# Four Strassen pairs instead of three in the second layer, and part of their adds on GpSimd

**Trace summary.** One profiled execution on the slowest core, in us unless ns is written; L12 is line 12 of the kernel. 1 busy time (PEld: TensorE's weight loads), 2 busy tenths in 40 slices (PEclk: granted clock), 3 DMA queues, 4 the chain that ended last, 5 costly groups with the idle time before them and its releaser, 6 DMA issues.

```text
span 370.1 us, 4495 instructions; the slowest of 8 cores (368.5 to 370.1 us)
## 1 busy us (share of the span) xinstructions
PE 347.0 (94%) x1527; PEld 286.9 (78%) x1527; DVE 317.9 (86%) x555; ACT 224.2 (61%) x342; POOL 85.7 (23%) x65
## 2 busy tenths in 40 slices
PE   0098999999999999999999999999999999999996
PEld 0087878888888888888888888888888888888885
DVE  1579888899999999999378879999999999789952
ACT  0849877665678555444535376777764776486532
POOL 0041815000006980005473324300030001400000
DMA  7999999100000000000000003333063303630093
GB/s 202 304 327 286 329 286 281 31 0 0 3 0 1 2 0 1 2 0 1 2 0 0 2 0 119 110 113 115 2 220 120 115 0 134 208 114 0 2 317 137
DMA packets 19175, 35.95 MB, mean 97 GB/s; under 512 B 1616, under 2 KB 1872, under 8 KB 19152
## 3 DMA queue, kind: packets, MB, share of 16 engines
q1 hardware_dynamic: 19152, 35.66, 30.4%
HBM read 18.88 MB, written 16.78 MB: 96 GB/s over the span
## 4 chain that ended last, share of the span: by engine, by line
PE 85%; SPq 7%; DMA 3%; ACT 2%; DVE 1%; issue 1%; ACTq 0%
PE acc L530 28%; PE acc L532 28%; PE acc L531 28%; SPq L405 6%; DMA ring<-x 3%; ACT unused_terms L562 1%; ACT more_sums L637 1%; DVE input_stats L807 0%; SPq L411 0%; PE acc L545 0%; PE acc L544 0%; PE acc L543 0%; DVE x_parts L957 0%; ACT acc L798 0%; DVE per_channel L841 0%
## 5 line engine op out<-in xcount | busy, mean ns | idle before, releaser
L530 PE MATMUL acc<-x_parts,w_lo 128*128 128x512 f32 x436 | 169.8, 389 | 1.5 <-ACT early_sums L637 1.0
L532 PE MATMUL acc<-x_parts,w_hi 128*128 128x512 f32 x436 | 169.6, 389 | 0.0
L531 PE MATMUL acc<-x_parts,w_hi 128*128 128x512 f32 x436 | 169.6, 389 | 0.0
L583 ACT ACTIVATE x_parts<-ring,moments 128x512 fp32r<-128x512 f32 x94 | 65.2, 720 | 52.2 <-PE acc L532 38.9
L530 PEld LDWEIGHTS acc<-x_parts,w_lo 128*128 128x128 f32 x436 | 81.9, 188 | 19.1 <-DVE x_parts L957 2.3
L957 DVE SCALAR_TENSOR_TENSOR x_parts<-ring,moments,x_parts 128x512 fp32r<-128x512 f32 x104 | 86.6, 865 | 10.8 <-ACT x_parts L583 7.8
L532 PEld LDWEIGHTS acc<-x_parts,w_hi 128*128 128x128 f32 x436 | 81.9, 188 | 17.1
L531 PEld LDWEIGHTS acc<-x_parts,w_hi 128*128 128x128 f32 x436 | 81.9, 188 | 17.0
L653 ACT ACTIVATE acc<-acc,bias 128x512 f32<-128x512 f32 x63 | 40.5, 657 | 15.4 <-PE acc L532 15.0
L964 DVE TENSOR_TENSOR ring<-ring,acc 128x512 f32<-128x512 f32 x63 | 40.7, 681 | 9.5 <-ACT acc L653 9.5
L815 DVE BATCH_NORM_STATS2 sum_stats<-ring 128x6 f32<-128x512 f32 x64 | 40.6, 681 | 4.0 <-POOL ring L447 4.0
(11 more groups left out here) (89 smaller groups left out, 315.1 us busy)
## 6 DMA issues: line engine op xcount, KB each, us to landing
ring<-x SPq DMA_DIRECT2D x64, 256.0 KB, 11.9
out<-ring SPq DMA_DIRECT2D x15, 1024.0 KB, 5.0
w_raw<-w SPq DMA_DIRECT2D x8, 256.0 KB, 11.4
out<-ring SPq DMA_DIRECT2D x3, 256.0 KB, 2.0
out<-ring SPq DMA_DIRECT2D x2, 128.0 KB, 1.7
bias<-b SPq DMA_DIRECT2D x1, 4.0 KB, 12.5
```

Source lines behind the costliest of these rows:

```text
L530: pe.matmul(bank, w_of(u, k, o, 1), x_hi(s), start=opens(u, k), stop=False)
L531: pe.matmul(bank, w_of(u, k, o, 0), x_lo(s), start=False, stop=False)
L532: pe.matmul(bank, w_of(u, k, o, 0), x_hi(s), start=False, stop=closes(u, k)).then_inc(steps_done, 1)
L583: act.activation(x_hi(slots[u, k]), ring[:, k, chunk_of(u)], ACT.Identity, bias=moments[:, k, 0, 0:1]).then_inc(hi_ready, 1)
```

**Starting point.**

| | before |
|---|---|
| median of 3 runs, slowest core | 372.23 us |
| the profiled execution's own time | 371.9 us |
| its span on the slowest core (all cores 368.5 to 370.1 us) | 370.1 us |
| PE busy (share of the span) | 347.0 us (94%) |
| DVE busy | 317.9 us (86%) |
| ACT busy | 224.2 us (61%) |
| POOL busy | 85.7 us (23%) |
| granted TensorE clock | 1.0 on all cores (0.999 on one) |

**Computes.**

```python
# x: (8, 64, 128, 512); per layer: W (512, 512), b (512,)
def _gn(v, G=32, eps=1e-5):
    B_, H_, W_, C_ = v.shape
    g = v.reshape(B_, H_, W_, G, C_ // G)
    m = jnp.mean(g, axis=(1, 2, 4), keepdims=True)
    s = jnp.var(g, axis=(1, 2, 4), keepdims=True)
    return ((g - m) / jnp.sqrt(s + eps)).reshape(v.shape)

x = x + jnp.tanh(jnp.einsum('btsd,do->btso', _gn(x), L0_W) + L0_b)
x = x + jnp.tanh(jnp.einsum('btsd,do->btso', _gn(x), L1_W) + L1_b)
```

**Modification.** The pairs become (19,20), (22,23), (25,26), (28,29), so that one plain unit lies between two pairs in place of two. The mixtures t3 and t2 of every pair but the first are made at the start of that plain unit. Of a pair's eight residual adds, the four late ones (outputs 2 and 3 of its first unit, 0 and 1 of its second) go from VectorE to GpSimd, which makes the next pair's t1 ahead of them. GpSimd starts the mixtures of the weights some steps earlier.

```diff
-SHARED = (20, 24, 28)
+SHARED = (19, 22, 25, 28)
...
-        def by_pool(u):
-            return u in POOL_UNITS
+        def by_pool(u, o):
+            return u in POOL_UNITS or (u in SHARED and o >= 2) or (u - 1 in SHARED and o < 2)
...
@@ SyncE, the stores
-                    sp.wait_ge(*sum_made(u, 1 if u - 1 in SHARED else KT - 1))
+                    sp.wait_ge(*sum_made(u, KT - 1))
+                    if shared(u):
+                        sp.wait_ge(*sum_made(u, 1))
...
@@ GpSimd
-            pool.wait_ge(steps_done, step_count[CHUNKS, KT - 1, KT - 1])
+            pool.wait_ge(steps_done, step_count[CHUNKS + 1, KT - 2, 0])
...
-            for u in SHARED:
-                pool.wait_ge(steps_done, step_count[u - 2, KT - 1, 0])
-                if pair(u):
-                    pool.wait_ge(*sum_made(SHARED[pair(u) - 1], 1))
+            pool.wait_ge(steps_done, step_count[SHARED[0] - 2, KT - 1, 0])
+
+            def make_t1(u):
+
                 for j in range(2):
+                    if pair(u):
+                        pool.wait_ge(*sum_made(SHARED[pair(u) - 1], j))
                     pool.tensor_tensor(t1[:, j], ring[:, j, chunk_of(u + 1)], ring[:, j, chunk_of(u)], ALU.subtract)\
                         .then_inc(t1_ready, 1)
+
+            make_t1(SHARED[0])
+            for u in SHARED:
+                if u != SHARED[-1]:
+                    make_t1(SHARED[pair(u) + 1])
+                for output in ((u, 2), (u, 3), (u + 1, 0), (u + 1, 1)):
+                    add(*output)
...
@@ ScalarE, the loop over halves
+                if u + 1 in SHARED[1:]:
+                    scale_x22(u + 1)
...
-                    if u + 2 in SHARED:
+                    if u + 2 == SHARED[0]:
                         scale_x22(u + 2)
...
@@ VectorE, the loop over halves
-                last = [(u - 2, 2), (u - 2, 3), (u - 1, 0), (u - 1, 1)] if u - 2 in SHARED else [(u - 1, o) for o in range(KT)]
+                last = [] if u - 2 in SHARED else [(u - 1, o) for o in range(KT)]
+                if u + 1 in SHARED[1:]:
+                    make_t(u + 1, "t3")
+                    make_t(u + 1, "t2")
...
-                    if u + 1 in SHARED:
+                    if u + 1 == SHARED[0]:
                         make_t(u + 1, "t2")
...
-                    if u + 2 in SHARED:
+                    if u + 2 == SHARED[0]:
                         make_t(u + 2, "t3")
```

More of the change, by code:

```diff
@@ L239, in shared @@
             return u in SHARED or u - 1 in SHARED
-        def by_pool(u):
-            return u in POOL_UNITS
-        pool_outputs = [output for output in outputs if by_pool(output[0])]
-        dve_outputs = [output for output in outputs if not by_pool(output[0])]
+        def by_pool(u, o):
+            return u in POOL_UNITS or (u in SHARED and o >= 2) or (u - 1 in SHARED and o < 2)
+        pool_outputs = [output for output in outputs if by_pool(*output)]
+        dve_outputs = [output for output in outputs if not by_pool(*output)]
         def sum_made(u, o):
-            if by_pool(u):
+            if by_pool(u, o):
                 return pool_added, pool_outputs.index((u, o)) + 1
```

**After the run.** New time over old: 1.010, so slower.

The changed kernel takes 375.95 us (median of 4 runs, 375.56 to 376.09) against 372.27 us of before measured with it, a ratio of 1.010 with a 95% interval of 1.0083 to 1.0118: 3.7 us slower.

A forecast was written before the change was run, and what follows sets the result against it. TensorE was taken to bound the second layer, with VectorE almost fully busy; 7 us of period waits plus 1 us at the first pair less 2.7 us gained gave 5.3 us slower, 377.5 us, range 369.4 to 386 us.

The forecast's parts named there:

- The gain of 12 matmuls: TensorE, second layer: a fourth Strassen pair removes 12 matmuls of 0.2267 us, 2.7 us, the whole possible gain.
- VectorE's own work of 28.9 us per period: One pair plus one plain unit: 20 longer and 26 shorter VectorE operations, 28.9 us against TensorE's 29.9 us.
- The hold-ups by GpSimd: Six GpSimd operations per period cost VectorE 3.3 us, so TensorE waits 2.3 us in each of three periods, 7 us.
- The price of one hold-up: VectorE beside GpSimd's t1 subtractions: two splits in 3.51 us in place of 1.33, about 1.1 us lost per GpSimd operation.
- The half: Estimate that half of the 1.1 us loss per GpSimd operation falls on VectorE, since elsewhere GpSimd seemed to wait.
- The preparation of the first pair: First pair starts 10.9 us earlier with the same VectorE preparation; 1 us of waiting was added.
- The sign: Whole kernel: 5.3 us slower, with chances of 0.65 for slower, 0.08 for within 0.2%, 0.27 for faster.
- The strongest way to the other side: GpSimd always yields, VectorE's 28.9 us fit into 29.9, nothing waits: 369.5 us; chance of faster overall 0.27.

**Why the prediction was right, and which of its terms were not.**

The prediction was 377.5 us, slower; measured 375.95 us, slower by 1.0%. The main cause is the one that it named: VectorE needs longer than TensorE for a period of one pair and one plain unit, because the four residual adds per pair that moved to GpSimd (the late adds) hold it up. VectorE's pattern repeats every 30.92 us after the change, TensorE's matmuls of a period take 29.92 us, and with the late adds cut to 32 of 512 columns VectorE's period is 28.83 us and all waits of TensorE behind the later pairs are gone (0.2 us above before in place of 3.7). What that run keeps, 2.7 us of waiting at the first pair, takes back the 2.7 us that the fourth pair's fewer matmuls gain.

Term by term:

- The gain of 12 matmuls, 2.7 us: borne out. The waits of TensorE after, 6.35 us, less 2.72 us give 3.6 us, where 3.7 were measured. With the late adds and GpSimd's mixtures of the weights both cut short, 1.9 us of waits are left and the median is 0.7 us below before, though the interval of that run touches no change.
- VectorE's own work of 28.9 us per period, without hold-ups: borne out, 28.83 us. With the late adds put back on VectorE the period was 31.24 us, which is 28.83 us and four adds of 0.60 us.
- The hold-ups by GpSimd, taken as half of 1.1 us for each of six operations (the four late adds and the two subtractions t1 for the next pair), 3.3 us per period: mis-sized. They are 2.1 us: two hold-ups of about 1.05 us during the four adds, and on the slowest core none by t1. So TensorE waits 1.0 us per period and not 2.3, in three periods 2.9 us and not 7. The price of one hold-up was nearly right (the 1.1 us compared a shown duration, 3.51 us, with a start-to-start time, 1.33 us; from start to start it is 1.06 us); how many of the six cost anything was a guess.
- The half stood for not knowing who yields. After the change it follows from what VectorE runs when GpSimd's operation becomes ready. t1 (3.54 us for two) came while VectorE was mostly combining products out of PSUM (where matmuls leave their results), and these operations kept their 0.60 us. The one split among them, with two inputs in SBUF, kept its 0.66 us, and GpSimd waited. The late adds came while VectorE ran a row of operations with two inputs in SBUF, and took 12.34 us for four, the first of them 6.99 us, until VectorE came to residual adds with one input in PSUM. From there on GpSimd was in, and held up two of the next four operations with two SBUF inputs. The Trainium skill (page "SBUF — State Buffer", section "SBUF: two separate sides") states that a GpSimd operation that reads SBUF and a VectorE operation with two SBUF inputs share a port pair, that whichever starts first has it for its whole instruction, and that "the other fully blocks". The trace agrees, by the 2.46 us for two mixtures beside GpSimd and 1.41 us without it.
- The preparation of the first pair, 1 us of waiting: mis-sized, 2.6 us. With three pairs, as close but the first one unit later, TensorE does not wait there. GpSimd's hold-ups during the mixtures of the weights are 0.6 us of it (the waits fall from 2.6 to 1.9 us with these mixtures cut short). How the other 1.9 us divide between t1's hold-up of 1.1 us (a VectorE operation of 4 columns in 1.26 us in place of 0.15), VectorE's 1.4 us of waiting for a high part from ScalarE, and VectorE's own work stays open; it was not tried.
- Not foreseen: 0.88 us near the end, where the fourth pair's late adds (6.39 us on GpSimd) hold up four VectorE operations and not two: two residual adds take 3.22 us in place of 1.29, and five splits of the last two units 5.46 us, where five take 3.3 from start to start undisturbed.

The two mis-sized terms went opposite ways, 4 us too much and 1.6 us too little, and the missed one took another 0.9 us back; that the sum came within 1.6 us of the time is partly luck. The sign was not: waits of 6.35 us stand against a gain of 2.72 us.

The strongest way to the other side, that GpSimd always yields, so that nothing waits and the time ends 2.7 us below before, did not occur. Had it in the periods, the first pair's waits would still have taken the gain: with the late adds cut to 32 columns the kernel took 0.2 us more than before. Moving the adds bought nothing: with four pairs and the late adds on VectorE the kernel takes 3.6 us more than before, with them on GpSimd 3.7 us. The Trainium skill (page "Perfetto Trace Analysis", section "Optimizing Scalar/DVE Operations") warns that offloading between these two engines might not help, as they share a read port; these two runs agree.

**What to carry to other kernels.**

Before trading TensorE work for VectorE work, add up both engines over one period of the steady pattern, with start-to-start times: here 29.92 against 28.83 us left 1.1 us, and anything above it became a wait for TensorE. Work moved from VectorE to GpSimd can be charged to VectorE again where VectorE then runs operations with two SBUF inputs (here four adds of 2.4 us came back as 2.1 us of hold-ups); look at what VectorE runs at the moment when the moved work becomes ready. A one-time preparation has a deadline too: bringing the first pair forward by one unit took 2.6 us of a gain of 2.7.

**What the runs showed of the hardware that was not expected.**

Here GpSimd was kept off for as long as VectorE ran operations with two SBUF inputs back to back: in the changed kernel the first of four adds took 6.99 us where undisturbed adds take 1.29, and even with adds of 32 columns the four took 6.56 us. An operation of 4 columns on VectorE took 1.26 us in place of 0.15 when GpSimd had come first.

Who comes first can hang on 0.01 us. The second subtraction of t1 and a VectorE split become ready together, at 283.33 us on the slowest core of the changed kernel's profiled execution, and there the split ran first in 0.74 us. On core 5 of the same execution GpSimd ran first at the second pair, so that t1 took 2.93 us in place of 3.54 and the split 1.83 us:

```profile
280.45 2.93 POOL L509 TENSOR_TENSOR t<-ring 128x512 f32<-128x512 f32 x2 [6.82 <-DVE ring L978]
...
282.09 1.83 DVE L971 SCALAR_TENSOR_TENSOR x_parts<-ring,moments,x_parts 128x512 fp32r<-128x512 f32 x1
```

TensorE's wait at the end of that pair was 2.1 us there and 1.0 us on the slowest core. In the other 23 places (three later pairs on eight cores) t1 took 3.53 to 3.55 us. The same happened on core 2 of the run with the late adds and the weight mixtures both cut short (t1 in 2.92 us, the split in 1.83).

TensorE's clock fell after a longer wait. In that last run core 2 waited 2.2 us at the end of the first pair, and soon after that, from 276.42 to 279.81 us, its matmuls came 0.43 us apart, at 1.2 GHz in place of 2.4 (granted clock 0.79 from 272 to 280 us, 1.00 around it). In this timeline of TensorE on that core the spacing can be read:

```profile
273.17 0.39 PE L547 MATMUL acc<-x_parts,shared_w 128*128 128x512 f32 x1
275.63 0.47 PE L545 MATMUL acc<-x_parts,w_lo 128*128 128x512 f32 x1 [2.07 <-DVE t L962]
...
276.42 0.63 PE L545 MATMUL acc<-x_parts,w_lo 128*128 128x512 f32 x1
276.85 0.63 PE L546 MATMUL acc<-x_parts,w_hi 128*128 128x512 f32 x1
```

That core's span is 392.2 us, the others' 388.8 to 389.5, and the slowest core is the time. In the profiled execution of the changed kernel the same is seen on core 5, after its wait of 2.1 us (granted clock 0.50 from 288 to 290 us); there VectorE used the delay to catch up, the next wait was gone and the one behind the fourth pair short (0.33 us), and TensorE's last matmul started at 370.57 us, on the slowest core at 370.70. The waits of 0.7 to 1.5 us on the other cores of these two executions were not followed by such a drop (granted clock 1.00 through the second layer).
